# Three of sixteen pairs of products summed by TensorE alone, in the value stage of the first layer

## The diff under test

For the pairs 4, 12 and 20 GpSimd makes no sum; TensorE adds both products of the pair onto `ps_acc`, eight matmuls instead of four, each product as soon as it is written. The counts on which the others wait follow: both ring buffers of such a pair come free when TensorE has added them.

```diff
--- before.py
+++ after.py
@@ -82,7 +82,24 @@
 
     steps0 = [(p, w) for p in range(2) for w in range(W0)]
     LAST = 2 * W0 - 2
-    released = [("acc_mm", 2 * j + 4) if j % 2 == 0 else ("pair", j // 2 + 1) for j in range(LAST)]
+    DIRECT = (4, 12, 20)
+
+    def acc_count(j):
+
+        return sum(8 if i in DIRECT else 4 for i in range(0, j + 1, 2))
+
+    def pair_count(j):
+
+        return sum(i not in DIRECT for i in range(0, j + 1, 2))
+
+    def release_of(j):
+
+        even = j - j % 2
+        if even in DIRECT:
+            return "acc_mm", acc_count(even) - (4 if j == even else 0)
+        return ("acc_mm", acc_count(j)) if j == even else ("pair", pair_count(even))
+
+    released = [release_of(j) for j in range(LAST)]
     NORM0 = L1.steps
 
     with ExitStack() as ctx:
@@ -448,8 +465,15 @@
 
                 def add_products(j, banks=range(4)):
                     p, w = steps0[j]
+                    if j in DIRECT:
+                        for e in range(2):
+                            pe.wait_ge(sem("pv"), j + e + 1)
+                            for d in banks:
+                                pe.matmul(ps_acc[:, d, :], ident[:, :], prod_of[(j + e) % RING][:, d, :], start=False,
+                                          stop=False, skip_group_check=True).then_inc(sem("acc_mm"), 1)
+                        return
                     if j < LAST:
-                        pe.wait_ge(sem("pair"), j // 2 + 1)
+                        pe.wait_ge(sem("pair"), pair_count(j))
                     else:
                         pe.wait_ge(sem("last_pair"), banks[0] // 2 + 1)
                     for d in banks:
@@ -857,7 +881,7 @@
                     copy(e_bank(W0 + w)[:, :], dots[:, w, :]).then_inc(sem("e_ps"), 1)
 
                 def acc_out(d):
-                    act.wait_ge(sem("acc_mm"), 2 * W0 - 4 + d + 1)
+                    act.wait_ge(sem("acc_mm"), acc_count(W0 - 4) + d + 1)
                     copy(o_bh[:, d, :], ps_acc[:, d, :]).then_inc(sem("acc_ev"), 1)
 
                 for w in range(W0):
@@ -1218,7 +1242,8 @@
                 if j == W0 + 10:
                     over_sum(0)
                     over_sum(1)
-                pair_sum(j)
+                if j not in DIRECT:
+                    pair_sum(j)
             norm_rstd(1, 0)
             norm_rstd(1, 1)
 
@@ -1375,7 +1400,7 @@
                                       Vb[:, 4 * p:4 * p + 4, w:w + D], ALU.mult).then_inc(sem("pv"), 1)
 
                 def over_sum(k):
-                    dve.wait_ge(sem("acc_mm"), 2 * LAST - 4 + 4 * (k + 1))
+                    dve.wait_ge(sem("acc_mm"), acc_count(LAST - 4) + 4 * (k + 1))
                     dve.tensor_tensor(o_bh[:, 4 + 2 * k:6 + 2 * k, :], ps_acc[:, 2 * k:2 * k + 2, :],
                                       rec[:, :].unsqueeze(1).to_broadcast([P, 2, D]), ALU.mult).then_inc(sem("o_last"), 1)
 
```

## What the kernel has to compute

```python
# _L0_xattn_ref: B, C, T = 16, 64, 512; HEADS = 8, hd = 8, WINDOW = 16
k_win = k[:, :, idx].reshape(B, H, hd, T, W)
v_win = v[:, :, idx].reshape(B, H, hd, T, W)
dots = jnp.einsum('bhdt,bhdtw->bhtw', qh, k_win) * scale
attn = jax.nn.softmax(dots, axis=-1)
out = jnp.einsum('bhtw,bhdtw->bhdt', attn, v_win)
out = out.reshape(B, C, T)
return _pointwise(Wo, bo, out)
...
x = x + _L0_xattn_ref(_layernorm(x, axis=-1), ctx_4096, ...)
```

## Where the time went without the edit

| | before |
|---|---|
| time, median of 3 (lowest, highest) | 2015.77 us (2014.45, 2015.85) |
| the profiled execution: its time, its span | 2016.09 us, 2014.3 us |
| TensorE (PE) busy, share of the span | 1948.0 us, 97% |
| VectorE (DVE) busy | 1412.1 us, 70% |
| ScalarE (ACT) busy | 755.4 us, 38% |
| GpSimd (POOL) busy | 592.3 us, 29% |

### One profiled run, no edit

How to read it: one execution, slowest core, us unless ns; L and a number is a source line. 1 busy time by engine, 2 the same in 40 slices (tenths; PEclk the granted TensorE clock), 3 DMA queues, 4 the chain that set the end, 5 groups by cost and what they waited for, 6 DMA issues and landing times.

```text
span 2014.3 us, 32776 instructions
## 1 busy us (share of the span) xinstructions
PE 1948.0 (97%) x12406; PEld 1619.2 (80%) x12406; DVE 1412.1 (70%) x2820; ACT 755.4 (38%) x1583; POOL 592.3 (29%) x389
## 2 busy tenths in 40 slices
PE   8797899999989999999999998999999999999998
PEld 2133799999867888888888886889898999999987
DVE  7998577777866666666666667667666666666685
ACT  2241533343453333333333333333333333333333
POOL 4895411110032232323233224222222222222112
PEclk9999999999999999999999999999999999999999
DMA  5102110110020111011111001010010101010001
GB/s 145 44 0 45 54 28 19 34 29 3 2 74 27 35 46 37 25 45 38 33 38 44 21 22 53 17 37 27 27 37 17 45 17 46 17 37 27 27 1 42
DMA packets 29771, 68.59 MB, mean 34 GB/s; under 512 B 6192, under 2 KB 7344, under 8 KB 29616
## 3 DMA queue, kind: packets, MB, share of 16 engines
q1 hardware_dynamic: 29232, 65.97, 11.0%
q10 hardware_dynamic: 384, 0.52, 0.1%
HBM read 60.13 MB, written 2.10 MB: 31 GB/s over the span
## 4 chain that ended last, share of the span: by engine, by line
PE 83%; DVE 7%; POOL 5%; issue 3%; ACT 1%; DMA 0%; DVEq 0%; POOLq 0%; ACTq 0%
PE ps_y L374 7%; PE ps_y L376 7%; PE ps_y L375 7%; PE ps_q L374 7%; PE ps_q L376 7%; PE ps_q L375 7%; PE ps_kv L374 6%; PE ps_kv L376 6%; PE ps_kv L375 6%; PE ps_s L651 6%; PE ps_qT L632 3%; POOL pv_prod L1209 3%; PE ps_pT L664 2%; PE ps_oT L686 2%; PE ps_kT L634 1%
## 5 line engine op out<-in xcount | busy, mean ns | idle before, releaser
L1151 POOL TENSOR_TENSOR rnorm<-meansq,mhalf 128x5 f32<-128x5 f32 (+1 forms) x128 | 159.4, 1245 | 946.9 <-DVE meansq L1558 946.9
L1554 DVE TENSOR_REDUCE sumsq<-squares 128x5 f32<-128x640 f32 (+1 forms) x128 | 113.6, 887 | 277.1 <-ACT squares L954 277.1
L374 PE MATMUL ps_kv<-wqkv_hi,hT_hi 128*128 128x256 f32 (+1 forms) x1024 | 294.4, 287 | 1.8 <-DVE qk_hat L1573 1.8
L376 PE MATMUL ps_kv<-wqkv_hi,hT_lo 128*128 128x256 f32 (+1 forms) x1024 | 287.8, 281 | 0.0
L375 PE MATMUL ps_kv<-wqkv_lo,hT_hi 128*128 128x256 f32 (+1 forms) x1024 | 287.6, 281 | 0.0
L788 ACT ACTIVATE oT_hi<-ps_oT 32x128 fp32r<-32x128 f32 (+3 forms) x256 | 104.2, 407 | 445.7 <-PE ps_oT L376 276.8
L374 PE MATMUL ps_y<-wo_hi,oT_hi 128*128 128x512 f32 x608 | 253.1, 416 | 3.6 <-DVE oT_lo L1277 3.5
L374 PE MATMUL ps_q<-wqkv_hi,hT_hi 128*128 128x512 f32 (+1 forms) x640 | 247.0, 386 | 0.0
L376 PE MATMUL ps_q<-wqkv_hi,hT_lo 128*128 128x512 f32 (+1 forms) x640 | 245.9, 384 | 0.0
L375 PE MATMUL ps_q<-wqkv_lo,hT_hi 128*128 128x512 f32 (+1 forms) x640 | 245.5, 384 | 0.0
L376 PE MATMUL ps_y<-wo_hi,oT_lo 128*128 128x512 f32 x608 | 241.0, 396 | 0.0
(11 more groups left out here) (329 smaller groups left out, 4209.1 us busy)
## 6 DMA issues: line engine op xcount, KB each, us to landing
stage<-in_l_qkv SPq DMA_DIRECT2D x64, 384.0 KB, 3.0
stage<-in_l_o SPq DMA_DIRECT2D x36, 512.0 KB, 3.7
stage<-in_l_qkv SPq DMA_DIRECT2D x16, 288.0 KB, 2.8
v_by_head<-v_padded SPq DMA_DIRECT2D x32, 66.0 KB, 2.3
ctxn<-in_ctx SPq DMA_DIRECT2D x8, 256.0 KB, 4.9
x<-in_x SPq DMA_DIRECT2D x4, 512.0 KB, 7.6
ctxT<-in_ctxT SPq DMA_DIRECT2D x1, 2048.0 KB, 7.9
out_x<-x SPq DMA_DIRECT2D x8, 256.0 KB, 2.0
```

Source lines behind the costliest of these rows:

```text
L374: pe.matmul(out, sh, mh, start=(k == 0), stop=False)
L376: last = pe.matmul(out, sl, mh, start=False, stop=(k == n - 1))
L1151: pool.tensor_tensor(rs[:, 0:k], ms[:, 0:k], mhalf[:, 0:k], ALU.pow).then_inc(sem("rnorm"), 1)
L1554: dve.tensor_reduce(ss[:, 0:nq], sq[:, 0:nq * d].rearrange("p (h c) -> p h c", h=nq), AX.X, ALU.add)\
```

## A guess before measuring

VectorE's products and reciprocal bound the value stage, not GpSimd's sums; TensorE's 6.9 us more, less 1.8 us slack and 0.8 us in hand, gave plus 4.3 us, carried on one for one: 2020.1 us, range 2016.5 to 2022.0 us.

## On the chip

New time over old: 1.003, so close to no change.

The changed kernel takes 2022.24 us (median of 7, 2017.82 to 2024.76), the kernel before 2014.97 us (median of 7, 2013.88 to 2015.85). The ratio is 1.003 with a 95% interval of 1.002 to 1.004: slower by 4 to 8 us, 7.3 us between the medians and 6 us by the ratio. Measured again later it is 2022.77 against 2017.63 us, 1.0025 (1.0014 to 1.0035), so about 5 us.

What follows compares the result with a forecast made beforehand.

Steps and rivals of the forecast that it cites:

- GpSimd's 13.5 us buy nothing: Value stage: all three direct pairs lie before pair 24, whose start products and reciprocal set, so saving 13.5 us gains nothing.
- The sum over TensorE: TensorE ahead of the reciprocal: 6.9 us more, less 1.8 us slack and 0.8 us in hand; reciprocal 4.2 to 4.3 us later.
- 1.8 us of slack won back over eight rounds: TensorE's rounds before the last weight sum: 4.3 us of work per 4.51 us round, 0.2 us slack each.
- 0.8 us in hand: Reciprocal of the weight sum, started at 153.39 us before the change: could take 0.8 us of TensorE's delay without moving.
- the last weight sum was to end 5.0 us later: TensorE ahead of the reciprocal: last weight sum ends about 5.0 us later, at 157.6 instead of 152.6 us.
- waits for ring buffers: VectorE's products: TensorE's lag holds up ring buffers by some 3.6 us, inside the same delay of the reciprocal.
- The course by which the time would have stayed near 2016 us: Rival: weight sums run into the rounds' waits, reciprocal hardly moves, time near 2016 us; same 0.36, faster 0.06.
- the third direct pair is free: End of the value stage: the third direct pair is done before the later pairs and closing matmuls need TensorE; adds nothing.
- The size of the whole, 4.3 us: Whole kernel: plus 4.3 us, forecast 2020.1 us; slower given 0.58.
- the range that ended at 2022.0 us: Whole kernel time: 2016.5 to 2022.0 us, to hold it 8 times in 10.
- the delay is carried on one for one by what follows: Behind the value stage: the serial output and norm steps pass on the whole 4.3 us.

## Review

### Why the prediction was right, and what it missed

The changed kernel took 7.3 us longer between the medians of the first measurement and 5.1 us in a later one. The main cause: TensorE had almost no time to spare ahead of the reciprocal of the weight sum, 0.2 us in a round of 4.51 us, and the change gives it 3.43 us more for each of the two direct pairs there. Its lag holds up VectorE's products and the reciprocal by 4.4 us, and the value stage ends 4.4 us later (in the first trace of the changed kernel; 6.1 and 7.0 us in the second). Twelve added matmuls in the kernel before, with all pair sums still on GpSimd, made the reciprocal 4.6 us late and gave a ratio of 1.0025 (1.0016 to 1.0033), the same as the change in the later measurement. With the direct pairs' second four matmuls left out the ratio was 1.0001 (0.9992 to 1.001).

- That GpSimd's 13.5 us buy nothing, because VectorE's dense row of products with the reciprocal in it decides when pair 24 can start, was right. With the three sums left out and TensorE's work as before, the time was unchanged (2017.95 against 2017.63 us), and GpSimd's wait ahead of pair 24 only grew, from 2.00 to 3.08 us.
- That VectorE's products do not get faster beside a freer GpSimd was taken for granted, and holds: a product takes 2.27 us in the trace of before and 2.28 us in that of the change. The Trainium skill, "GPSIMD Engine Reference", section 8, names contention with VectorE instructions that have two SBUF inputs. The traces agree with it: the products have one input in PSUM and do not feel GpSimd, while of the two halves of VectorE's own last pair, with both inputs in SBUF, the first took 1.59 us and the second, begun beside a running pair sum, 5.52 us in the trace of before.
- The sum over TensorE was right to 0.2 us in the first trace. Forecast were 6.9 us more for two direct pairs, 1.8 us of slack won back over eight rounds, 0.8 us in hand, so a reciprocal 4.2 to 4.3 us later; it came 4.4 us later. How it got there was described rightly too: the last weight sum was to end 5.0 us later and ended 5.2 us later, waits for ring buffers were to hold up VectorE by 3.6 us of the delay and did so by 3.5 us, and the last 0.5 us is the reciprocal's own wait for the weight sum. The course by which the time would have stayed near 2016 us, with TensorE's work running into the waits of the rounds, did not come: TensorE used them up and ran without a gap from pair 2 to pair 14.
- That the third direct pair is free was right: with pair 20 alone as a direct pair the reciprocal and pair 24 started as before, and the ratio was 1.0002 (0.9993 to 1.0011).
- The size of the whole, 4.3 us, was small: 7.3 us between the medians of the first measurement, 5.1 us in the second, and 2022.24 us lies just above the range that ended at 2022.0 us. What the sum lacked is that a TensorE that bounds the stage also shows its clock. In one of the two traces of the change, pair 2, which opens TensorE's row, ran largely at the lower level, 5.40 in place of 3.70 us, and the reciprocal came 1.7 us later still. With TensorE's work of before, in the run with VectorE held up for 9.6 us, the same pair took 5.40 us too, and VectorE reached the place of the reciprocal no later, 59.7 us after the first product. How often the pair is slow is not known; two of eight traces had it. The Trainium skill, "TensorE: Matmul & The Clock Gate", Part 1, calls the number of matmuls that run cold variable from run to run of one kernel. The two traces of the change agree: the same pair took 3.70 us in one and 5.40 us in the other.
- That the delay is carried on one for one by what follows is not shown, and that the whole came out near the forecast is in part luck. VectorE held up by instructions whose results nobody reads, ahead of the reciprocal, made the stage 4.1 us longer and the whole 1.6 us by the ratio (interval -0.2 to 3.4); a hold of 9.6 us gave 7.7 us (5 to 10.5). Behind the stage the traces differ by up to 6.4 us for the same instructions, part of it in stretches of lower clock, as where the next layer's weights arrive (7.3 against 5.6 us for the same projections). Why the shorter delay without TensorE's load cost less than the same delay with it is open; the slow pair 2 would account for 1.7 us of it, but of the three traces with the added load, two of the change and one of the kernel before with twelve more matmuls, only one had it.

### What to carry to other kernels

An engine's row in the chain of waits is no proof that work taken from it shortens the stage: look for the first place where it waits for somebody else, and count only what is saved behind that place. Before work is moved to another engine, count that engine's slack per round (here 0.2 us of 4.5 us) and the waits of others that hang on its counts, above all buffers of a ring. Work of the same size can be free a few steps later: behind the last weight sum a direct pair cost nothing.

### What the runs showed of the hardware

A difference of a quarter of a per cent has the size of what the granted clock does to one and the same program: eight traces took between 1826.7 and 1833.1 us for the same instructions behind the value stage, and TensorE's clock was at the lower level there for about 7.6 us in the shortest and 19.0 us in the longest of them. The order of the others does not follow these sums throughout. The executions of the kernel before lay between 2013.79 and 2019.69 us in one set of rounds; how much of that is the clock is not shown.

GpSimd's idleness changed nothing for VectorE's products, but a pair sum held up a VectorE instruction with both inputs in SBUF: in the trace of before the second half of the last pair (128x1024 elements) took 5.52 us and ended at 179.1 us, 1.1 us after the pair sum of GpSimd beside it (178.05 us), while the first half, begun before that pair sum, took 1.59 us. A second place in the same trace agrees: a subtraction of 128x1024 elements took 1.57 us when it began 0.45 us before a pair sum and 3.33 us when it began beside it, at 101.77 us, and it too ended 1.07 us after the pair sum (104.03 us). The seven other traces have this to within 0.02 us. It looks as if VectorE had waited for the end of GpSimd's instruction; no run was made to test it. VectorE's reciprocal of 128x512 elements took 3.34 us, a copy of the same elements out of the same bank 0.62 to 0.67 us.
